# Building the attention's one-hot matrices on ScalarE instead of VectorE

### What is the reference?

```python
def _gat_layer(x, src, dst, W, a_src, a_dst, b):
    h = (x @ W).reshape(N, H, C)                      # 6250 x 4 heads x 24
    e = leaky_relu(alpha_s[src] + alpha_d[dst], 0.2)
    m = segment_max(e, dst)
    ex = exp(e - m[dst])
    den = segment_sum(ex, dst)
    msg = h[src] * (ex / (den[dst] + 1e-16))[:, :, None]
    return segment_sum(msg, dst).reshape(N, H * C) + b
for l in range(3):
    x = relu(_gat_layer(x, src, dst, W[l], att_src[l], att_dst[l], bias[l]))
```

### Which lines change?

VectorE's `hots`, one `is_equal` comparison over two groups, is removed with its four calls a pair of batches. ScalarE makes each group instead by `hot_of`: for each of eight tiles the absolute difference between the row number 0 to 127 and the edge's node number, |iota - REL|, and then over the whole group Relu(1 - |iota - REL|), which is 1 where they are equal and 0 elsewhere. ScalarE makes two groups of the next batch before the exponentials of a batch and two behind them. VectorE writes the negated node numbers once for each layer, where it wrote a single number before.

```diff
@@ ScalarE, attention @@
+                def hot(slot, it, n):
+                    hot_of(t, slot, 8 * U * it + U * n, 8 * it + n, 8, place=1)
+
+                act.wait_ge(rel_ready, 3 + l)
+                for q in range(BG):
+                    hot(q, 0, q)
+
+                def batch(it, half, more=True):
+                    nxt, n = BG * (1 - half), BG * (half + 1)
+                    if more:
+                        hot(nxt, it, n)
+                        hot(nxt + 1, it, n + 1)
+                    exps(half, it)
+                    if more:
+                        hot(nxt + 2, it, n + 2)
+                        hot(nxt + 3, it, n + 3)
+
                 for it in range(BATCHES // 2):
-                    exps(0, it)
-                    exps(1, it)
+                    batch(it, 0)
+                    batch(it, 1, more=it < BATCHES // 2 - 1)
@@ VectorE @@
-            def hots(slot, k, groups):
-
-                n = U * groups
-                return v.tensor_tensor(HOT[:, slot:slot + groups, :, :].rearrange("p s k n -> p (s k) n"),
-                                       iota_row[:, :].unsqueeze(1).broadcast_to([P, n, P]),
-                                       REL[:, ds(k, n)].unsqueeze(2).broadcast_to([P, n, P]), ALU.is_equal)
-
...
-                v.memset(plan[:, 7:8], 0.0).then_inc(rel_ready, 1)
+                v.tensor_scalar(REL_neg[1], REL[:, 0:TILES], -1.0, None, ALU.mult).then_inc(rel_ready, 1)
...
-                def hot(it, n):
-
-                    hots(n % 8, 8 * U * it + U * n, 2).then_inc(SEM["hot_built"], 2)
-
-                def head(it, half, adds, turn, hot_next):
+                def head(it, half, adds, turn):
...
-                    hot_next(0)
                     reply()
                     turn(2)
...
                     adds(4)
-                    hot_next(2)
                     reply()
```

More of the change, by code:

```diff
@@ L1956, in batch @@
                     if more:
-                        head(it + half, 1 - half, adds, lambda q: turned(it, BG * (half + 1) + q),
-                             lambda q: hot(it, BG * (half + 1) + q))
+                        head(it + half, 1 - half, adds, lambda q: turned(it, BG * (half + 1) + q))
                     adds(BT - adds.tile)
@@ L1962, in _ @@
                     turned(0, q)
-                head(0, 0, lambda n: None, lambda q: None, lambda q: hot(0, q))
+                head(0, 0, lambda n: None, lambda q: None)
                 for it in range(BATCHES // 2):
```

### What did one profiled run look like?

How to read it: one execution, slowest core, us unless ns; L and a number is a source line. 1 busy time by engine, 2 the same in 40 slices (tenths; PEclk the granted TensorE clock), 3 DMA queues, 4 the chain that set the end, 5 groups by cost and what they waited for, 6 DMA issues and landing times.

```text
span 12911.9 us, 134309 instructions
## 1 busy us (share of the span) xinstructions
PE 6375.1 (49%) x36085; PEld 5484.1 (42%) x36085; DVE 5751.3 (45%) x16150; ACT 1887.1 (15%) x4810; POOL 8319.3 (64%) x8396
## 2 busy tenths in 40 slices
PE   0198821455555559995444444444444443444443
PEld 0188611234444447774333333333333343333333
DVE  8455300133222341224555555555555564555555
ACT  0199300044444430000000000000000000000000
POOL 1877777467777730002777777577777757777775
PEclk8555765766666659997555555555555555555555
DMA  8144511122222207663222222222222222222222
GB/s 271 23 103 103 145 48 40 53 56 54 53 53 53 53 17 238 213 211 115 64 64 64 65 64 64 53 64 64 64 65 64 64 55 62 64 64 66 64 64 56
DMA packets 1052968, 1038.36 MB, mean 80 GB/s; under 512 B 641834, under 2 KB 758358, under 8 KB 1052336
## 3 DMA queue, kind: packets, MB, share of 16 engines
q1 hardware_dynamic: 704544, 611.05, 16.3%
q0 software_dynamic: 264160, 337.47, 12.9%
q10 hardware_dynamic: 83664, 82.78, 2.0%
HBM read 935.74 MB, written 96.55 MB: 80 GB/s over the span
## 4 chain that ended last, share of the span: by engine, by line
POOL 59%; issue 21%; PE 11%; DVE 5%; ACTq 2%; DMA 1%; DVEq 1%; ACT 0%; POOLq 0%; SPq 0%; PEldq 0%
POOL sb_HG L565 46%; POOL edge_counts L626 13%; PE sums L958 3%; ACTq L651 2%; DVE sb_ACC L1938 1%; PE psA L958 1%; PE psB L958 1%; PE sums L895 1%; PE psC L958 1%; PE psD L958 1%; DMA sb_HG<-attention_table,sb_NOW 1%; PE psA L843 1%; PE psD L853 0%; PE psD L877 0%; PE psC L853 0%
## 5 line engine op out<-in xcount | busy, mean ns | idle before, releaser
L565 POOL DMA_INDIRECT sb_HG<-attention_table,sb_NOW x4992 | 5070.1, 1016 | 1571.8 <-issue 1490.5
L895 PE MATMUL sums<-sb_HG 128*128 128x100 f32 x9984 | 2078.1, 400 | 447.5 <-issue 439.6
L895 PEld LDWEIGHTS sums<-sb_HG 128*128 128x128 f32 x9984 | 2045.3, 314 | 457.5 <-issue 457.5
L626 POOL DMA_INDIRECT edge_counts<-sb_HG x1625 | 1631.1, 1004 | 765.3 <-issue 495.0
L565 POOL DMA_INDIRECT sb_HG<-feature_table,sb_NOW x1612 | 1522.2, 944 | 556.3 <-issue 490.8
L1938 DVE TENSOR_TENSOR sb_ACC<-sb_ACC,sums 128x100 f32 x4992 | 1273.7, 255 | 933.3 <-PE sums L895 357.9
L905 PEld LDWEIGHTS sums<-sb_HG 128*128 128x128 f32 x6656 | 1325.6, 300 | 314.9 <-issue 314.7
L905 PE MATMUL sums<-sb_HG 128*128 x6656 | 1341.6, 385 | 143.3 <-ACT sb_HG L695 72.1
L1477 DVE TENSOR_TENSOR sb_ACC<-sb_ACC,sums 128x97 f32 (+1 forms) x3328 | 848.7, 255 | 605.9 <-PE sums L905 136.6
L1071 PE MATMUL psD<-sb_ident,sb_SB 128*128 128x128 f32 x156 | 74.1, 475 | 2099.1 <-DVE sb_SB L1819 2099.1
L760 ACT ACTIVATE psC<-sb_SB 128x128 f32<-128x128 f32 x156 | 43.8, 281 | 6590.8 <-DVE sb_SB L1891 6590.8
(11 more groups left out here) (443 smaller groups left out, 9052.2 us busy)
## 6 DMA issues: line engine op xcount, KB each, us to landing
sb_HG<-edge_counts SPq DMA_DIRECT2D x1152, 256.0 KB, 3.3
sb_H<-rel_rows SPq DMA_DIRECT2D x312, 512.0 KB, 3.8
sb_HG<-attention_table,sb_NOW POOLq DMA_INDIRECT x4992
sb_HG<-in_edge_attr_dram SPq DMA_DIRECT2D x201, 384.0 KB, 3.5
edge_counts<-sb_LW ACTq DMA_DIRECT2D x12, 6272.0 KB, 42.5
edge_counts<-sb_HG POOLq DMA_INDIRECT x1625
sb_HG<-feature_table,sb_NOW POOLq DMA_INDIRECT x1612, 2.5
sb_EA<-in_edge_attr_dram SPq DMA_DIRECT2D x201, 128.0 KB
```

What stands on the lines that cost most here:

```text
L565: pool.indirect_dma_start(to, None, rows, bass.IndirectOffsetOnAxis(ap=index, axis=0)).then_inc(landed, 16)
L626: pool.indirect_dma_start(every_count, bass.IndirectOffsetOnAxis(ap=slot_of[:, f:f + 1], axis=0), tally[:, f:f + 1], None).then_inc(scatte ...
L895: last = nc.tensor.matmul(bank[:, k // 4, k % 4 * width:(k % 4 + 1) * width], HOT[:, hot, k, :], G[:, slot, k, 0:width], start=True, stop= ...
```

### How fast was the old version?

| | before |
|---|---|
| median of 3 runs | 12916.29 us (12902.06 to 12917.15) |
| the profiled execution | 12913.76 us, span 12911.9 us |
| busy: GpSimd (POOL) | 8319.3 us, 64% of the span |
| busy: TensorE matmul / weight load | 6375.1 us, 49% / 5484.1 us, 42% |
| busy: VectorE (DVE) | 5751.3 us, 45% |
| busy: ScalarE (ACT) | 1887.1 us, 15% |
| chain that ended last | POOL 59%, issue 21%, PE 11%, DVE 5% |

### What was expected?

GpSimd's gathers, run end to end, were taken to bound the attention. Hold-up -359, remaining VectorE work +25, layer ends -12 and negated node numbers +6 gave -340 us: 12576 us, range 12535 to 12645 us.

### What happened to the run time?

Faster: a run takes 2.6% less time than it did.

| | before | after |
|---|---|---|
| median, beside each other on the chip | 12909.17 us (12896.53 to 12917.15, 4 runs) | 12564.08 us (12562.95 to 12573.28, 4 runs) |
| ratio | | 0.9735 (95% interval 0.9718 to 0.9752) |
| span of the profiled execution | 12911.9 us | 12571.5 us |

The kernel is faster by 345 us; the prediction said 340 us, 12576 us within 12535 to 12645 us.

What follows compares the result with a forecast made beforehand.

Steps and rivals of the forecast that it cites:

- GpSimd bounds the stage: In attention, 4992 gathers with their gaps, 5070.1 + 1571.8 = 6642 us, run end to end and set the stage's length.
- The hold-up: In attention, VectorE's comparisons lengthen GpSimd's gathers by 359 us, 1.15 us for each of 312; removing them gains this.
- other VectorE work: In attention, remaining VectorE instructions still delay gathers they meet at new moments; estimated 25 us lost from the gain.
- The ends of the layers: In each of three layers' last head, two comparisons of 2286 ns leave; counted as 4 us a layer, 12 us saved.
- the negated node numbers, +6 us: Written before the first gather of each layer; estimated to cost 2 us each, 6 us in all.
- ScalarE takes the work on without setting the pace: In each attention batch, ScalarE's four groups take under 25 us, against 40 us for 32 gathers with gaps.
- The rival: In attention, ScalarE's chain delays the exponentials; each of 156 batches takes 43.5 us, about 13056 us; slower given 0.03.

### Why was the prediction right?

**The main cause is the gathers that were held up, not the load of any engine.** The kernel's attention is paced by 4992 gathers that GpSimd issues end to end. VectorE's `is_equal` comparison with both inputs in SBUF, 2.28 us long and made 312 times, kept each gather that started during it from working until it was over: 306 gathers, together 341 us longer than the usual 944 ns. With the comparisons gone the gathers' busy time fell by 338.3 us (1016 to 948 ns each), of 340.4 us by which the profiled execution became shorter. With the comparisons kept on VectorE and only one of their inputs moved to PSUM, none of the 359 gathers that started inside one was held up: 952 ns each, 12597.9 us instead of 12903.01. With every comparison made twice, the gathers took 1089 ns each and the kernel 13280.08 us.

The Trainium skill has a rule that fits on its page "SBUF — State Buffer", section "Who interferes with whom": "A DVE instruction with two SBUF inputs contends with a GpSimd instruction that reads SBUF", and one with at most one SBUF input, outside the modes that use both ports, does not. The runs agree: a gather, which takes its row numbers from SBUF, took 2.33 us when it started inside a comparison with two SBUF inputs, and 0.94 us inside the one with an input in PSUM.

Point by point:

- **GpSimd bounds the stage.** Right. After the change it still issues a gather every 1.25 us, and each layer's stretch from first to last gather shrank from 2196.1, 2195.2 and 2196.0 us to 2083.4, 2082.9 and 2082.8 us, together 338 us. The 1571.8 us of gaps that the prediction spread over the batches hold 51.8 us of waits ahead of the layers' first gathers, so a batch took 42.2 us and not 42.6; the gain does not depend on it.
- **The hold-up, put at 359 us or 1.15 us for each comparison, less 25 us that other VectorE work goes on causing.** Right in sum, -334 us against -338 us; the split inside it was a little off. The comparisons cost 341 us, 1.09 us each; the rest of the 359 us was short hold-ups by other VectorE instructions. Of those, 4992 x (948 - 944) ns = 20 us are there after the change, where 25 us had been put. With one input of the comparison in PSUM the gathers got back 5070.1 - 4753.3 = 316.8 us and not 341 us, because the bf16 comparison right behind then held up more gathers, for 33 us instead of the 9 us in the kernel before. In the kernel after it costs 11 us; that difference makes up the 21.5 us that the change got out of the gathers beyond what PSUM did.
- **The ends of the layers, put at -12 us, and the negated node numbers, +6 us.** The signs were right, the sizes too large: together -2.5 us instead of -6. Counted from the starts of the gathers, from the last one to the end of the kernel it was 73.1 us and is 71.5 us; from the last gather of a layer to the first of the next, 105.7 and 106.0 us became 105.8 and 105.0 us. The negated node numbers took 1.03 us a layer, not 2. The last head of a layer (VectorE's work from the last rows to their maxima) lost two comparisons of 2.28 us, but VectorE now waits for TensorE in it. Its first instruction and the first behind it, before (L1819, L1877) and after (L1825, L1881), with the waits after:

```profile
12841.40 0.29 DVE L1819 TENSOR_TENSOR sb_SB<-sb_HG,sb_OUT 128x128 f32<-128x128 f32 x1 [11.86 <-DMA sb_HG<-attention_table,sb_NOW]
...
12858.09 0.55 DVE L1877 TENSOR_REDUCE sb_LW<-psB 128x128 f32<-128x384 f32 x1
...
12502.45 0.29 DVE L1825 TENSOR_TENSOR sb_SB<-sb_HG,sb_OUT 128x128 f32<-128x128 f32 x1 [10.66 <-DMA sb_HG<-attention_table,sb_NOW]
...
12507.51 0.49 DVE L1815 TENSOR_SCALAR sb_EA<-sb_H,sb_iota_col 128x1024 bf16<-128x1024 bf16 x1 [1.45 <-PE psD L1090]
...
12514.75 3.06 DVE L1942 TENSOR_TENSOR sb_ACC<-sb_ACC,sums 128x100 f32 x8 [1.30 <-PE sums L912]
...
12517.73 0.55 DVE L1881 TENSOR_REDUCE sb_LW<-psB 128x128 f32<-128x384 f32 x1
```

  That head went from 16.7 us to 15.3 us: of 4.6 us removed, only 1.4 us was gained. The comparisons had filled time in which VectorE would have waited anyway. That does not hold the other way: with every comparison made twice, this head took 21.1 us.
- **ScalarE takes the work on without setting the pace, bounded at 25 us of 40 us a batch.** Right. A group takes eight differences, 2.4 us since they overlap, and a Relu of 1.06 us, some 14 us for four groups:

```profile
10015.28 2.45 ACT L691 ACTIVATE sb_H<-sb_iota_row,sb_H 128x128 f32<-128x128 f32 x8
10017.76 1.06 ACT L695 ACTIVATE sb_HG<-sb_H 128x1024 f32<-128x1024 f32 x1
```

  The rival, that ScalarE's chain would make the exponentials late and each batch 43.5 us long, did not come true: ahead of the exponentials ScalarE waited 3935.1 us for VectorE's exponents. Nor did the changes between Abs, Relu and Exp cost a further table load; the trace has one, of 1283 ns, for the whole of the attention:

```profile
L760 ACT ACTIVATE psC<-sb_SB x156: 281/281/281, 6090.2 to 12519.8; 128x128 f32<-128x128 f32 x156
L760 ACT ACT_TABLE_LOAD  x1: 1283/1283/1283, 6060.8 to 6060.8; - x1
```

  The Trainium skill's page "ScalarE: Activation LUTs", section "Table sets: the hidden batching unit", says that relu and abs come with every table set, that of exp too; the single load agrees.

ScalarE was therefore one way of ending the hold-up and not the reason for the gain: reading one input of the comparison out of PSUM gave 305 us by itself, of the 345 us. What ScalarE adds is about 34 us by the medians and 23.1 us by the profiled spans; 21.5 us of the latter are gathers, and the rest is mostly the shorter ends.

### What carries over to other kernels?

Where one engine paces a kernel, compare the duration of its commonest instruction in two stages: 68 of the 72 ns between 1016 and 944 ns, times 4992, were 338 us of the gain, though that engine showed no wait beyond its usual 0.3 us gaps in the stretch read. Then look in the timeline for what ran beside the long ones. If a VectorE instruction with two SBUF inputs runs beside GpSimd's indirect DMAs, take one input from PSUM or give the work to another engine, and look at the VectorE instruction right behind it too. VectorE's time in itself, at 45% busy, was worth nothing here except some 1.4 us at the end of each layer.

### What did the runs show of the hardware that was not expected?

- The hold-up depends on the start alone. With both inputs in SBUF all 306 gathers that started 0.57 to 1.26 us into a comparison were held, and each ended 0.81 or 0.82 us after the comparison's end. The 7 that started within 6 ns of the comparison's start were not held; of the 299 that were already running, 295 took less than 0.96 us and the longest 1.04 us. No comparison took longer than 2327 ns, so they were hardly held up in turn.
- A short VectorE instruction with one tensor as input, the bf16 comparison of 0.48 us, holds a gather up as well, in the one read 1.17 us instead of 0.94 with the same 0.82 us behind its end. By the same section of the Trainium skill's "SBUF — State Buffer" a `tensor_scalar` can enter a mode that uses both ports; that fits, but no run here took that instruction out of it.
